# Count stage of a graph-network kernel: one-hots of a slot laid side by side, keys doubled in their table

**Trace summary.** One profiled execution on the slowest core, in us unless ns is written; L12 is line 12 of the kernel. 1 busy time (PEld: TensorE's weight loads), 2 busy tenths in 40 slices (PEclk: granted clock), 3 DMA queues, 4 the chain that ended last, 5 costly groups with the idle time before them and its releaser, 6 DMA issues. The chain is left out here.

```text
span 3917.7 us, 71544 instructions
## 1 busy us (share of the span) xinstructions
PE 3450.6 (88%) x22186; PEld 2832.6 (72%) x22186; DVE 2508.3 (64%) x7306; ACT 1042.5 (27%) x2385; POOL 1897.5 (48%) x1970
## 2 busy tenths in 40 slices
PE   5899999999999999978888888888888888888884
PEld 5877777777785666646777777777777777777773
DVE  4277799777652344446666666666676666667666
ACT  4354444445440011112221211222222121221210
POOL 5060011122010222317777777777777777777770
PEclk7599999999999999986666666666666666666666
DMA  5232233355305787752222222222222222222244
GB/s 163 98 122 113 107 122 119 122 136 133 122 1 192 222 235 231 234 166 74 54 54 55 55 54 54 54 54 54 55 55 54 54 54 55 54 55 55 54 49 106
DMA packets 148908, 382.01 MB, mean 98 GB/s; under 512 B 39270, under 2 KB 83230, under 8 KB 140450
## 3 DMA queue, kind: packets, MB, share of 16 engines
q1 hardware_dynamic: 55222, 230.15, 16.1%
q0 software_dynamic: 61648, 127.82, 15.8%
q10 hardware_dynamic: 31676, 19.47, 1.6%
HBM read 259.00 MB, written 119.89 MB: 97 GB/s over the span
## 5 line engine op out<-in xcount | busy, mean ns | idle before, releaser
L1866 POOL DMA_INDIRECT G<-x_tab,idx x1620 | 1534.2, 947 | 537.1 <-issue 518.4
L2037 DVE TENSOR_TENSOR ACC<-pu,ACC 128x140 f32 x1650 | 486.7, 295 | 405.4 <-issue 256.9
L1949 PE MATMUL pu<-MSG,OH 128*128 128x140 f32 x3300 | 665.3, 359 | 89.8 <-DVE ACC L2037 85.8
L1949 PEld LDWEIGHTS pu<-MSG,OH 128*128 128x128 f32 x3300 | 574.9, 249 | 115.6 <-DVE ACC L2037 109.1
L1938 PE MATMUL px<-ADG,OHT 128*128 128x4 f32 x3270 | 615.0, 315 | 0.0
L1938 PEld LDWEIGHTS px<-ADG,OHT 128*128 128x128 f32 x3270 | 586.7, 273 | 12.5
L903 PE MATMUL psR<-SPL,AE 128*128 128x384 bf16 x3038 | 570.3, 328 | 0.0
L866 ACT CAST AE<-psA 128x784 bf16<-128x784 f32 x496 | 399.4, 813 | 450.4 <-PE psA L889 345.2
L1578 PE MATMUL psR<-SPL,AE 128*128 128x384 bf16 x3038 | 508.3, 327 | 6.9 <-DMA AE<-a_tab 6.9
L1578 PEld LDWEIGHTS psR<-SPL,AE 128*128 128x128 bf16 x3038 | 296.6, 98 | 197.1 <-DMA AE<-a_tab 7.3
L1886 ACT COPY OHT<-pt 128x512 f32<-128x512 f32 (+1 forms) x436 | 238.3, 558 | 684.4 <-PE pt L1925 683.2
(11 more groups left out here) (409 smaller groups left out, 3516.0 us busy)
## 6 DMA issues: line engine op xcount, KB each, us to landing
a_tab<-AE SPq DMA_DIRECT2D x62, 1568.0 KB, 5.6
AE<-a_tab SPq DMA_DIRECT2D x62, 800.0 KB, 5.0
AE<-a_tab SPq DMA_DIRECT2D x62, 768.0 KB, 4.4
G<-x_tab,idx POOLq DMA_INDIRECT x1620
at_in<-in_edge_attr SPq DMA_DIRECT2D x50, 250.0 KB
x_tab<-H ACTq DMA_DIRECT2D x13, 264.0 KB, 3.6
ae_t<-AEP ACTq DMA_DIRECT2D x13, 256.0 KB, 6.4
x_keep<-X ACTq DMA_DIRECT2D x13, 256.0 KB, 3.4
```

The costliest lines, as they stand in the source:

```text
L1866: pool.indirect_dma_start(G[:, u % 3, j, :], None, x_tab, bass.IndirectOffsetOnAxis(ap=idx[:, u % 3, j:j + 1], axis=0)).then_inc(s_g[u % 3 ...
L1949: mm = pe.matmul(pu[:, k[0], k[1]:k[1] + MW], OH[:, u % 4, j, :], MSG[:, u % 2, j, :], start=True, stop=True)
L2037: dve.tensor_tensor(a, pu[:, k[0], k[1]:k[1] + MW][:, None, :], a, ALU.add).then_inc(s_c, 1)
```

**Starting point.**

| | value |
|---|---|
| time, median of 3 | 3921.67 us |
| profiled execution, time and span | 3919.59 us, 3917.7 us |
| TensorE busy over the span | 3450.6 us (88%) |
| VectorE busy over the span | 2508.3 us (64%) |
| ScalarE busy over the span | 1042.5 us (27%) |
| OHL one-hot of a block slot, L982, 128x1024 | 392 times, mean 690 ns |
| OHH one-hot of a block slot, L984, 128x784 | 392 times, mean 559 ns |
| OHL one-hot of an overflow slot, L990, 128x2048 (window 560 to 660 us) | 54 times, mean 1216 ns |
| copy of a unit's counts to A, L866, 128x784 | 496 times, mean 813 ns |
| count matmuls of block slots, L889, 98 columns | 3136 times |
| feature matmuls, L903, 384 columns | 3038 times |

**Computes.**

```python
h = jnp.maximum(_layernorm(x), 0.0)
# layer 0
def _mean_aggregate(h, src, dst):
    summed = jax.ops.segment_sum(h[src], dst, num_segments=N_NODES)
    cnt = jax.ops.segment_sum(jnp.ones_like(dst, dtype=h.dtype), dst, num_segments=N_NODES)
    return summed / jnp.maximum(cnt, 1.0)[:, None]
def _sage_conv(h, src, dst, W_l, W_r, b):
    return _mean_aggregate(h, src, dst) @ W_l.T + h @ W_r.T + b
g = jax.nn.relu(_sage_conv(h, src, dst, W1l, W1r, b1))
g = _sage_conv(g, src, dst, W2l, W2r, b2) + h
x = x + layernorm(g) * gamma + beta
# layer 1
h = jnp.maximum(_layernorm(x), 0.0)
# logits = leaky_relu(a_src[src] + a_dst[dst] + a_edge), softmax over the edges of a dst,
# out = segment_sum(alpha * (h @ W)[src], dst) + bias
x = x + gat(h, src, dst, edge_attr, ...)
```

**Modification.** In the count stage the one-hots of a node become contiguous (128 numbers of OHL, 49 of OHH, padded to 50 in overflow slots), and so do the count columns that a matmul writes to PSUM. The table of keys (LH) holds each key twice in neighbouring places, and the comparison that makes a one-hot runs over pairs of elements in its innermost dimension where it ran over four. ScalarE's copy now reads PSUM with a step of 49 f32 along its innermost dimension and writes A as before. The number of matmuls and their columns stay as they were.

```diff
-            LH = sb("LH", [P, 2, 2, 2, P // 2], BF16, at)
-            iol = sb("iol", [P, P, 4], BF16, at)
-            OHL = sb("OHL", [P, 4, 4, P, 4], BF16, at)
-            OHH = sb("OHH", [P, 4, 4, N_BLK, 4], BF16, at)
+            ODD = N_BLK + N_BLK % 2
+            LH = sb("LH", [P, 2, 2, P, 2], BF16, at)
+            iol = sb("iol", [P, P], BF16, at)
+            OHL = sb("OHL", [P, 4, UN_S, P], BF16, at)
+            OHH = sb("OHH", [P, 4, UN_S * ODD], BF16, at)
...
-                    if fetched[f] < NPR:
-                        act.copy(LH[:, f % 2].rearrange("p n t k -> p n k t"),
-                                 psT[:, 0:2 * P].rearrange("p (n k t) -> p n k t", n=2, t=2)).then_inc(s_lh, 1)
-                    else:
-                        act.copy(LH[:, f % 2].rearrange("p n t k -> p (n t k)"), psT[:, 0:2 * P]).then_inc(s_lh, 1)
+                    act.copy(LH[:, f % 2], psT[:, 0:2 * P].rearrange("p (n c) -> p n c", n=2)[:, :, :, None]
+                             .to_broadcast([P, 2, P, 2])).then_inc(s_lh, 1)
...
                         act.copy(A[i % 2][:, :, UN_S * u:UN_S * (u + 1)].rearrange("p h (k s) -> p k h s", k=2),
-                                 psA[:, n % 2, :, 0:W8].rearrange("p k (h s) -> p k h s", s=8)).then_inc(s_ev, 1)
+                                 psA[:, n % 2, :, 0:W8].rearrange("p k (s h) -> p k h s", s=8)).then_inc(s_ev, 1)
...
-                    if order[i] < N_BLK:
-                        for s in range(UN_S // 2):
-                            to = psA[:, n % 2, s // 4, 0:W8].rearrange("p (h s) -> p s h", s=8)
-                            mm = pe.matmul(to[:, 2 * (s % 4):2 * (s % 4) + 2], OHL[:, n % 4, s // 4, :, s % 4],
-                                           OHH2[:, n % 4, s // 4, :, :, s % 4], start=True, stop=True)
-                    else:
-                        for s in range(UN_S):
-                            mm = pe.matmul(psA[:, n % 2, s // 8, s % 8:W8:8], OHL[:, n % 4, s // 4, :, s % 4],
-                                           OHH[:, n % 4, s // 4, :, s % 4], start=True, stop=True)
+                    w, step = (2 * N_BLK, 2 * N_BLK) if order[i] < N_BLK else (N_BLK, ODD)
+                    for c in range(UN_S * N_BLK // w):
+                        to = c * w % W8
+                        mm = pe.matmul(psA[:, n % 2, c * w // W8, to:to + w], OHL[:, n % 4, c],
+                                       OHH[:, n % 4, c * step:c * step + w], start=True, stop=True)
...
-                        dve.tensor_tensor(OHL[:, n % 4, 0:2], iol[:, None].to_broadcast([P, 2, P, 4]),
-                                          spread(low, P), ALU.is_equal)
...
+                    pairs = order[i] < N_BLK
+                    k, w = (UN_S // 2, 2 * N_BLK) if pairs else (UN_S, ODD)
+                    q = LH[:, f % 2, :, UN_S * u + order[i] % 2:UN_S * (u + 1):2] if pairs else LH[:, f % 2, :, UN_S * u:UN_S * (u + 1)]
+
+                    def one_hot(out, key, w):
+                        return dve.tensor_tensor(
+                            out.rearrange("p (s h t) -> p s h t", s=k, t=2),
+                            iol[:, 0:w].rearrange("p (h t) -> p h t", t=2)[:, None].to_broadcast([P, k, w // 2, 2]),
+                            key[:, :, None, :].to_broadcast([P, k, w // 2, 2]), ALU.is_equal)
+                    one_hot(OHL[:, n % 4, 0:k].rearrange("p s h -> p (s h)"), q[:, 0], P)
+                    one_hot(OHH[:, n % 4, 0:k * w], q[:, 1], w).then_inc(s_oh, 1)
```

More of the change, by code:

```diff
@@ L764, in count_sums @@
             A = [flat_tile(0), flat_tile(1)]
-            OHH2 = OHH[:].rearrange("p n g h s -> p n (g h s)").rearrange("p n (g d h s) -> p n g d h s", g=2, d=2, s=4)
             W8 = N_BLK * 8
@@ L804, in _ @@
             def _(pool):
-                pool.iota(iol[:], pattern=[[1, P], [0, 4]], base=0, channel_multiplier=0,
+                pool.iota(iol[:], pattern=[[1, P]], base=0, channel_multiplier=0,
                           allow_small_or_imprecise_dtypes=True).then_inc(s_io, 1)
```

**Estimate beforehand.** The prediction took TensorE to bound the count stage in block slots and VectorE in overflow slots. It summed 3921.7 - 125 (count matmuls) + 12 (given back) + 1 (overflow slots) = 3810 us, range 3786 to 3852.

**Outcome.** The edit saved 3.4% of the run time.

The changed kernel takes 3787.82 us (median of 8 runs, 3782.82 to 3795.67); the kernel before, beside it, 3921.8 us (8 runs, 3917.17 to 3926.51). The ratio is 0.9659 (95% interval 0.9648 to 0.9669), 134 us less, inside the range of 3786 to 3852 and 22 us under the 3810 that was predicted.

What follows compares the result with a forecast made beforehand.

Steps and rivals of the forecast that it cites:

- half-rate columns: Count matmuls in TensorE: strided columns cost 0.84 ns per further column, where feature matmuls pay at most 0.43 ns.
- The size of the saving: Block units: contiguous count matmuls take 98 x 0.43 + 8 = 50 ns, saving 0.32 us per unit, 125 us over 392.
- What came back: Block slots: about 12 us of the saving given back where VectorE's keys and sums bunch up.
- little slack: Block slots after the change: TensorE's part falls to 11.3 us per slot, against VectorE's work of 10.8 us.
- Overflow slots: Slots paced by VectorE: no gain, and 16 more elements per unit cost about 1 us in all.
- The rival outcome: VectorE's one-hots over pairs fall to half their element rate, kernel about 4200 us; chance of slower 0.10.

**Why the prediction was right.**

**The main cause.** The kernel became 134 us faster because the 3136 count matmuls of the block slots, which set the pace there together with the feature matmuls, take 45 ns in place of 90. From the start of a group of eight to the start of the feature matmuls behind it the trace shows 0.72 us before and 0.36 to 0.37 us after, and a whole unit takes 1.50 us for 1.87. The prediction read half-rate columns from two shapes of the kernel before (49 ns for 49 columns, 90 ns for 98, so 0.84 ns per further column, against at most 0.43 in matmuls of 384 contiguous columns), and that was right. After the change the same two shapes give 26 and 45 ns, 0.39 ns per column.

**Which step it was.** The prediction left this open: it said only that columns must be contiguous in SBUF and in PSUM. Both are needed. With only the PSUM columns stepped again (eight f32 apart) a matmul of 98 columns took 79 to 81 ns and the kernel 3898.9 us, 0.9933 of the kernel before. With only the moving operand stepped again (8 bytes) it took 88 ns, and the kernel 3919.2 us (0.9982), nearly the whole loss. With both, as before the change, 90 ns. The costs don't add, so with either half alone the kernel would have kept most of its old time. Stepped weights alone left the 98-column matmuls at 45 ns and the stage at 748 us.

The Trainium skill (PSUM — Partial Sum Buffer, the specifications at its head) says that any non-contiguous pattern in PSUM slows matmuls significantly; for the write of a matmul this case's traces agree, with 80 ns against 45. The sentence speaks of matmuls alone, and ScalarE's copy, which now reads f32 49 apart, stays at 813 ns. The Trainium skill (SBUF — State Buffer, Specifications) asks for two accesses per 16-byte line for full bandwidth, which a bf16 operand 8 bytes apart has; here such a moving operand ran at half rate (88 ns against 45), so for TensorE's moving operand the measurement decides against it.

**The size of the saving.** The prediction took 50 ns for a contiguous matmul of 98 columns; it was 45. It took 0.43 ns per column from 164 ns over 384 columns, which already holds the fixed part of a matmul, and added 8 ns of fixed part again. Without that, (164 - 8)/384 = 0.41 ns per column gives 48 ns; the other 3 ns come from the 0.39 ns per column that the short matmuls show, for which no run gives a reason. A unit of the changed kernel saved 0.37 us in place of 0.32 (counts 0.36, the feature matmuls behind them 0.01), so the 392 block units could save 145 us, not 125.

**What came back.** The prediction gave back 12 us, because VectorE, with little slack, would hold TensorE up where its work bunches. In the traces the stage is 128 us shorter and the overflow slots gave 1 of them, so about 18 of the 145 us came back. That the two sizes are near each other is luck, as the mechanism was another. The 27 block slots behind the overflow slots kept all of it (79.8 us, which is 27 x 8 x 0.37), with VectorE busy 96% and TensorE without a gap; the block slots from 300 us on had none either, so the little slack cost nothing there. The 22 slots ahead of them kept 47.4 us of the 65 that they would have at that rate. One event makes up most of the difference: TensorE stood 9.7 us because VectorE stood 11.6 us for a fetch of source numbers that GpSimd had issued between 49 scatters, and behind the stop the granted clock was 0.50 (1.2 GHz) from 262.5 to 265 us, so that the work from 262.2 to 267.1 us took some 1.8 us longer than its usual 3.1. With that fetch issued ahead of the scatters the next one was late in its place, by 4.7 us, and the stage took 741 us in place of 748, though no change of the total could be told.

**Overflow slots.** The prediction said that they gain nothing, since VectorE sets their pace. They went from 193.8 to 192.8 us, though their matmuls fell from 49 to 26 ns. With the high one-hots left out, so that VectorE had less to do, the same slots took 154 us and the stage 700 us.

**The rival outcome.** The danger was that a comparison over pairs of elements would cost VectorE its rate, for about 4200 us. It didn't: the one-hots took 685 to 690 and 558 ns as before. That this hangs on the doubled keys is shown by the kernel in which each key stands once and is spread with a step of 0: 1212 and 963 ns, and 4265.1 us. The Trainium skill (Vector Engine (DVE) Microarchitecture Reference, Performance modes) says that the two-per-cycle mode for 16-bit operands wants an innermost step of 1 on every operand, and that one element read over and over as an input ran one per cycle; this case's trace agrees, with 1.04 ns per element against 0.52.

**The rest of the 134 us.** The two profiled executions differ by 126.6 us (3919.59 and 3792.99), the medians by 134. The profiled execution after lies 5 us above its median, and single runs of either kernel spread over 9 to 13 us, so these 7 us have no cause that needs to be sought. Of the 22 us by which the kernel came out under the 3810 that was predicted, the larger saving per unit makes 20 and the overflow slots 2 (1 gained where 1 was to be lost), less the 6 us by which more came back; what is left is of the size of that spread.

**What to carry to other kernels.**

Read the start-to-start time of a matmul at two widths in the timeline: a slope of 0.8 ns per column where the granted clock is 1.00, against 0.4 elsewhere in the kernel, was here the sign of stepped columns. Mend the moving operand and the PSUM output together, as either alone kept most of the loss here (105 and 123 of the stage's 128 us), and leave the weights for last. If the contiguous layout needs a value spread along a row of 16-bit elements, keep it twice in the table, so that VectorE reads pairs with a step of 1; and when one engine gets faster, look at the fetches that feed it, and what else their queue issues between them.

**What was not expected of the hardware.**

- A step of the moving operand (8 bytes) and a step in PSUM (32 bytes) cost a 98-column matmul 43 and 34 ns alone, but 45 ns together. By whole units of eight counts and seven feature matmuls it is 0.36 and 0.31 us alone, 0.37 together.
- Sixteen matmuls of 49 columns, each with its own load of 128 contiguous weight columns, ran at 26 ns each; with the weights 8 bytes apart at 33 ns. The Trainium skill (TensorE: Matmul & The Clock Gate, "Wait — 56ns, not 53.3ns?") gives a floor of about 25 ns from start to start, and this trace agrees with its 26 ns.
- ScalarE's copy from PSUM took 813 ns at a step of one f32 and at a step of 49.
- A stop of 9.7 us in the middle of a stage at granted clock 1.00 was followed by at least 2.5 us at 0.50 (1.2 GHz): seven 384-column matmuls took 2.24 us in place of 1.14.
